# Projection with x as the moving operand, transposed q and k in memory, and attention by four heads and 128 queries, in a decoder layer

### What does this kernel compute?

```python
B, T, D = 4, 1024, 1024;  H, HKV = (16, 4);  DH = 64;  GROUP = 4
q = (x @ Wq).reshape(b, t, H, DH)
k = (x @ Wk).reshape(b, t, HKV, DH)
v = (x @ Wv).reshape(b, t, HKV, DH)
q = _apply_rope(q, sin, cos, half)
k = _apply_rope(k, sin, cos, half)
qg = q.reshape(b, t, HKV, GROUP, DH)
att = jnp.einsum('bthgd,bshd->bhgts', qg, k) / sqrt(DH)
att = softmax(where(causal, att, -inf))
y = jnp.einsum('bhgts,bshd->bthgd', att, v).reshape(b, t, d)
out = y @ Wo
# then
x = _layernorm(x + attention(x))
x = _layernorm(x + cross_attention(x, ctx))
x = _layernorm(x + feed_forward(x))
```

### Which lines change?

The projection now takes 512 rows of x at a time. The weights, laid out by the host in six pairs of 128-column blocks (v, k, four of q), are the standing operand and the transposed x the moving one, so its results come out transposed. The pairs are loaded and split one by one. q and k are rotated across partitions and stored transposed; only v is transposed back on TensorE. Attention loads q and k transposed, so that it no longer transposes or doubles them. Its unit is 128 queries of the four heads of a group: a row of scores (up to 1024 columns, two banks) is one maximum and one exponential, the combining of halves is gone, and one transpose job carries the same 128 keys of all four heads, as does the matmul with v. The scores have two rings of two banks, the transposes two banks (four before), the V products two (one before). The order on each engine is a written list in place of slots.

```diff
+    PAIRS = 2 + HKV
+    Q_TILES = 4
...
+    def load_q(self, sp, qT, group, t, v):
+        r = v % self.Q_TILES
+        rows = slice(group * GROUP * P, (group + 1) * GROUP * P)
+        sp.dma_start(self.qT[:, r].bitcast(F32), qT[rows, t * P:(t + 1) * P].rearrange("(h p) t -> p h t", p=P))\
+            .then_inc(self.q_loaded[r], 16)
+    def load_k(self, sp, kT, group, to=None):
+        to = self.kT if to is None else to
+        for half in range(2):
+            sp.dma_start(to[half * DH:(half + 1) * DH].bitcast(F32),
+                         kT[group * P:(group + 1) * P, :].rearrange("(s d) t -> d s t", d=DH)).then_inc(self.k_loaded, 16)
...
+        w_hi = sb("w_qkv_hi", [P, PAIRS, KD, 2, P], F32R)
+        w_lo = sb("w_qkv_lo", [P, PAIRS, KD, 2, P], F32R)
...
+        ps_x = [bank(f"ps_x{i}") for i in range(2)]
+        ps_v = [bank(f"ps_v{i}") for i in range(2)]
+        ps_w = [bank(f"ps_w{i}", 2) for i in range(2)]
...
+            def project(n, pair, k):
+                q = n * PAIRS + pair
                 if k == 0:
+                    after(pe, evacuated, q - 1)
+                if pair == 0:
+                    pe.wait_ge(xT_lo_ready, n * KD + k + 1)
+                if n == 0 and k % LATE == 0:
+                    pe.wait_ge(w_lo_ready, 2 * pair + k // LATE + 1)
+                for s, (w, xs) in enumerate(((w_hi, xT_hi), (w_lo, xT_hi), (w_hi, xT_lo))):
+                    for c in range(2):
+                        last = nc.tensor.matmul(ps_w[q % 2][:, c * BANK:(c + 1) * BANK], w[:, pair, k, c, :], xs[:, slot(n, k), :],
                                                 start=(k == 0 and s == 0), stop=(k == KD - 1 and s == 2))
                 if k == KD - 1:
                     last.then_inc(projected, 1)
+                elif pair == PAIRS - 1:
+                    last.then_inc(xT_used, 1)
...
+            def transpose_values(n):
+                pe.wait_ge(evacuated, n * PAIRS + VALUES + 1)
+                after(pe, lo_ready, (n - 1) * PAIRS + VALUES + 1)
+                for c in range(2):
+                    for t in range(TILES):
+                        last = nc.tensor.transpose(ps_v[c][:, t * P:(t + 1) * P].bitcast(F32R), vT_words[:, c, t * P:(t + 1) * P],
                                                    K.ident_r[:])
...
+            def rotate(q):
+                pool.wait_ge(evacuated, q + 1)
+                nc.gpsimd.tensor_tensor(product[:, 0, :], product[:, 0, :], product[:, 1, :], ALU.subtract)
+                nc.gpsimd.tensor_tensor(product[:, 2, :], product[:, 2, :], product[:, 3, :], ALU.add).then_inc(rotated, 1)
...
+class AttentionPlan:
+    TILES = (7, 0, 6, 1, 5, 2, 4, 3)
+    ORDER = {
+        "PE": "STVTSVTVTSVTVSTTVSVTVSSTVSTSVTVSTVTSTVTSVTVSVVTSSVTSTVSTSVTVSTTSVVTVTSVVSTSVTSTSVTSTSVTSVTSTVVVTSTSVVSTV",
+        "DVE": "LMRLLMLLMRLMLMLRMMLLMRMRLLMLLMLMLMLRMMLMRLLMRMLLMLRLMLRMLMRMLRMLMLMLMRRLLMMLLMLMLMRR",
+        "ACT": "HHEEHEHHEHYHEEHEHEYHEHHYEHHEYHEHHEEHEEHYEHHEHHEHYHEHEEHEEHHEHEHEYHHEYHEHEHEE",
+        "POOL": "NNANNNNNNNANNNNANANNNNNANNNNANNANNNNANNN",
+    }
+    BEHIND = dict(S=0, M=0, E=9, R=1, N=26, T=11, H=21, L=12, V=13, Y=6, A=10)
+    UNITS = len(TILES)
+    ROWS = UNITS * GROUP
+    JOBS = sum(t + 1 for t in TILES)
+    GROUPS = B * HKV
+    PER_GROUP = dict(S=ROWS, M=ROWS, E=ROWS, R=ROWS // 2, N=ROWS, T=JOBS, H=JOBS, L=JOBS, V=JOBS, Y=UNITS, A=UNITS)
+    def __init__(self):
...
+        S_RING, T_RING, O_RING, Q_RING, PT, Y_RING, STORE_BEHIND = 2, 2, 2, staging.Q_TILES, 8, 4, 10
...
+            def scores(n):
+                v, h = n // GROUP, n % GROUP
+                group, tt = plan.unit(v)
+                if h == 0:
+                    pe.wait_ge(q_loaded[v % Q_RING], (v // Q_RING + 1) * 16)
+                    if v % UNITS == 0:
+                        pe.wait_ge(k_loaded, (group + 1) * 32)
+                after(pe, exp_done, n - S_RING + 1)
+                banks = 1 + tt // CHUNK
+                for m in range(banks):
+                    first = m * BANK
+                    wide = max(min(width(n) - first, BANK), 2 * P)
+                    for part in range(2):
+                        nc.tensor.matmul(out[:, first:first + wide], qT[:, v % Q_RING, h, :],
+                                         kT[group % 2][:, part, first:first + wide],
+                                         start=(part == 0), stop=(part == 1 and m < banks - 1))
+                nc.tensor.matmul(out[:, width(n) - P:width(n)], K.ident_h[:], K.mask[:], start=False, stop=True)\
+                    .then_inc(s_done, 1)
+            def transpose(k):
+                v, j = plan.job(k)
+                if j == 0:
+                    pe.wait_ge(p_normed, GROUP * (v + 1))
+                after(pe, pT_lo_ready, k - T_RING + 1)
+                for h in range(GROUP):
+                    last = nc.tensor.transpose(ps_t[k % T_RING][:, h * P:(h + 1) * P].bitcast(F32R), prob_words[:, k % JOBS, h, :],
+                                               K.ident_r[:])
+                last.then_inc(p_transposed, 1)
+            def multiply(k):
+                v, j = plan.job(k)
+                group, tt = plan.unit(v)
+                if j == 0:
+                    after(pe, y_copied, v - O_RING + 1)
+                    if v % UNITS == 0:
+                        pe.wait_ge(v_loaded[group % 2], (group // 2 + 1) * 16)
+                pe.wait_ge(pT_lo_ready, k + 1)
+                for part, pT in enumerate((pT_hi, pT_lo)):
+                    last = nc.tensor.matmul(ps_o[v % O_RING][:], v_sb[:, group % 2, j].rearrange("p e d -> p (e d)"), pT[:, k % PT, :],
+                                            start=(j == 0 and part == 0), stop=(j == tt and part == 1))
+                last.then_inc(pv_done, 1)
...
+            def exponential(n):
+                v = n // GROUP
+                act.wait_ge(max_ready, n + 1)
+                if n % GROUP == 0:
+                    after(act, p_transposed, plan.end(v) - JOBS + 1)
+                nc.scalar.activation(probabilities(prob, n), ps_s[n % S_RING][:, 0:width(n)].rearrange("p (j k) -> p j k", k=P),
+                                     ACT.Exp, bias=neg_max[:, n % ROWS:n % ROWS + 1], accum_out=row_sum[:, n % ROWS:n % ROWS + 1])\
+                    .then_inc(exp_done, 1)
+            def split_high(k):
+                act.wait_ge(p_transposed, k + 1)
+                after(act, pv_done, k - PT + 1)
+                nc.scalar.activation(pT_hi[:, k % PT, :], ps_t[k % T_RING][:], ACT.Copy).then_inc(pT_hi_ready, 1)
+            def copy_y(v):
+                act.wait_ge(pv_done, plan.end(v) + 1)
+                after(act, y_ready, v - Y_RING + 1)
+                nc.scalar.activation(y_both[:, v % Y_RING, :], ps_o[v % O_RING][:], ACT.Copy).then_inc(y_copied, 1)
...
+            def maximum(n):
+                dve.wait_ge(s_done, n + 1)
+                nc.vector.tensor_reduce(neg_max[:, n % ROWS:n % ROWS + 1], ps_s[n % S_RING][:, 0:width(n)], axis=AX.X, op=ALU.max,
                                         negate=True).then_inc(max_ready, 1)
 
+            def reciprocal(m):
+                pair = slice(2 * m % ROWS, 2 * m % ROWS + 2)
+                dve.wait_ge(exp_done, 2 * m + 2)
+                nc.vector.reciprocal(factor[:, pair], row_sum[:, pair]).then_inc(factor_ready, 1)
+            def split_low(k):
+                dve.wait_ge(pT_hi_ready, k + 1)
+                nc.vector.tensor_tensor(pT_lo[:, k % PT, :], ps_t[k % T_RING][:], pT_hi[:, k % PT, :].bitcast(F32), ALU.subtract)\
+                    .then_inc(pT_lo_ready, 1)
...
+            def scale(n):
+                if n % 2 == 0:
+                    pool.wait_ge(factor_ready, n // 2 + 1)
+                row = probabilities(prob, n)
+                nc.gpsimd.tensor_scalar(row, row, factor[:, n % ROWS:n % ROWS + 1], 1.0, ALU.mult, ALU.mult).then_inc(p_normed, 1)
```

More of the change, by code:

```diff
@@ L204, in project_qkv @@
-        w_loaded = [sem(f"w_loaded{i}") for i in range(STAGE)]
+        bank = lambda name, n=1: ctx.enter_context(nc.psum_tensor(name, [P, n * BANK], F32))
+        NB = B * T // BANK
+        PAIRS = staging.PAIRS
+        PQ = NB * PAIRS
+        VALUES, KEYS, QUERIES = 0, 1, 2
+        TILES = BANK // P
+        LATE = 4
+        w_in, product = staging.weights, staging.product
+        w_hi = sb("w_qkv_hi", [P, PAIRS, KD, 2, P], F32R)
+        w_lo = sb("w_qkv_lo", [P, PAIRS, KD, 2, P], F32R)
@@ new lines, in project_qkv @@
+        cos_sb = sb("cos_sb", [P, T])
+        sin_sb = sb("sin_sb", [P, T])
+        with nc.sbuf_tensor("x_words", [P, TILES, D], F32R) as x_words:
+            x_words = x_words[:]
+        x_in = sb("x_in", [P, TILES, D])
+        xT_hi = sb("xT_hi", [P, KD + LATE, BANK], F32R)
+        xT_lo = sb("xT_lo", [P, KD + LATE, BANK], F32R)
+        with nc.sbuf_tensor("vT_words", [P, 2, BANK], F32R) as vT_words:
+            vT_words = vT_words[:]
+        vT = sb("vT", [P, 2, BANK])
+        split = sb("split", [P, 2, 2, BANK], F32R)
```

(203 more changed lines are left out.)

729 lines of the change are left out of this document (188 added, 541 removed).

### What did one profiled run look like?

One profiled execution on the slowest core, in us unless ns is written; L12 is line 12 of the kernel. 1 busy time (PEld: TensorE's weight loads), 2 busy tenths in 40 slices (PEclk: granted clock), 3 DMA queues, 4 the chain that ended last, 5 costly groups with the idle time before them and its releaser, 6 DMA issues. The chain is left out here.

```text
span 2668.8 us, 41701 instructions
## 1 busy us (share of the span) xinstructions
PE 2509.1 (94%) x14138; PEld 2038.9 (76%) x14153; DVE 1800.1 (67%) x3409; ACT 1307.3 (49%) x3163; POOL 993.6 (37%) x1362
## 2 busy tenths in 40 slices
PE   8999999979999999999999989999979999999797
PEld 6888888868777777777777767888868878788543
DVE  4333333349999999999999977644444656565698
ACT  3111111139888888988888872100132323231298
POOL 1222222226666666566666652111110101010297
PEclk9999999989999999999999999999989999999899
DMA  5333334332232223322222335443321222212265
GB/s 183 128 123 117 117 126 166 118 126 68 85 88 83 80 82 94 110 82 84 84 80 82 90 92 193 158 158 126 118 87 64 75 83 75 83 63 79 110 222 205
DMA packets 126720, 292.90 MB, mean 110 GB/s; under 512 B 10288, under 2 KB 34096, under 8 KB 126512
## 3 DMA queue, kind: packets, MB, share of 16 engines
q1 hardware_dynamic: 126512, 290.23, 32.5%
HBM read 155.98 MB, written 117.44 MB: 102 GB/s over the span
## 5 line engine op out<-in xcount | busy, mean ns | idle before, releaser
L966 POOL TENSOR_SCALAR prob<-prob,factor 128x512 f32<-128x512 f32 (+3 forms) x768 | 434.1, 584 | 374.2 <-DVE factor L912 374.2
L840 ACT ACTIVATE prob<-ps_s,neg_max 128x512 f32<-128x512 f32 (+3 forms) x768 | 484.6, 631 | 76.1 <-DVE neg_max L888 75.6
L746 PE MATMUL ps_s<-kT,qT 128*128 128x512 f32 (+2 forms) x1536 | 464.4, 385 | 11.5 <-ACT prob L840 9.4
L888 DVE TENSOR_REDUCE neg_max<-ps_s 128x1 f32<-128x512 f32 (+3 forms) x768 | 420.9, 548 | 76.5 <-PE ps_s L751 54.1
L923 DVE TENSOR_TENSOR pT_lo<-ps_t,pT_hi 128x512 fp32r<-128x512 f32 (+2 forms) x640 | 382.1, 598 | 5.1 <-ACT pT_hi L853 5.1
L853 ACT ACTIVATE pT_hi<-ps_t 128x512 fp32r<-128x512 f32 (+2 forms) x640 | 368.4, 576 | 29.1 <-PE ps_t L787 23.6
L787 PE MATMUL ps_t<-ident_r,prob_words 128*128 128x128 f32 x2304 | 302.3, 241 | 45.9 <-DVE pT_lo L923 43.1
L787 PEld LDWEIGHTS ps_t<-ident_r,prob_words 128*128 128x128 f32 x2304 | 260.9, 141 | 85.8 <-DVE pT_lo L923 49.2
L802 PE MATMUL ps_o<-pT_hi,v_sb 128*128 128x512 f32 (+2 forms) x640 | 264.4, 413 | 1.3 <-ACT y_both L859 1.3
L369 ACT ACTIVATE split<-rot 128x1536 fp32r<-128x1536 f32 x32 | 47.6, 1488 | 442.9 <-POOL rot L462 442.9
L746 PEld LDWEIGHTS ps_s<-kT,qT 128*128 128x128 f32 x1536 | 234.2, 192 | 15.0 <-issue 11.3
(11 more groups left out here) (186 smaller groups left out, 4894.5 us busy)
## 6 DMA issues: line engine op xcount, KB each, us to landing
qkv<-split SPq DMA_DIRECT2D x32, 1536.0 KB, 6.3
qk_sb<-qkv SPq DMA_DIRECT2D x15, 2560.0 KB, 10.2
x_in<-x SPq DMA_DIRECT2D x64, 512.0 KB, 3.4
x_in<-in_x SPq DMA_DIRECT2D x32, 512.0 KB, 7.1
y_low<-y_both SPq DMA_DIRECT2D x128, 128.0 KB, 2.4
yT<-y_sb SPq DMA_DIRECT2D x128, 128.0 KB, 2.3
x_res<-in_x SPq DMA_DIRECT2D x32, 512.0 KB, 3.6
x<-x_res SPq DMA_DIRECT2D x32, 512.0 KB, 2.6
```

The lines of the kernel that those rows point to most:

```text
L746: last = nc.tensor.matmul(out[:, 0:wide], qT[:, parity, tt * P:(tt + 1) * P], kT[:, group, part, first:first + wide], start=(part == 0), s ...
L840: nc.scalar.activation(prob[c][:, parity, i, first:first + width], ps_s[n % S_RING][:, 0:width], ACT.Exp, bias=neg_max[:, parity, p:p + 1] ...
L888: nc.vector.tensor_reduce(neg_max[:, parity, p:p + 1], ps_s[n % S_RING][:, 0:width], axis=AX.X, op=ALU.max, negate=True).then_inc(max_read ...
L966: nc.gpsimd.tensor_scalar(row, row, factor[:, parity, p:p + 1], 1.0, ALU.mult, ALU.mult).then_inc(p_normed, 1)
```

### What were the times without the change?

| | |
|---|---|
| median of 3 runs | 2669.71 us (2665.95 to 2686.43) |
| profiled execution, its own time | 2670.56 us |
| its span | 2668.8 us, granted TensorE clock 0.966 |
| PE / PEld busy | 2509.1 us (94%) / 2038.9 us (76%) |
| DVE busy | 1800.1 us (67%) |
| ACT busy | 1307.3 us (49%) |
| POOL busy | 993.6 us (37%) |
| DMA | 292.90 MB, mean 110 GB/s |

### What was predicted before the run?

PE was taken to bound the projection and to remain the limit in attention. 2670 - 97 (PE's attention work) + 7 (v) - 5 (start) + 7 (rings) = 2582, about 2580 us, between 2525 and 2640 us.

### Faster or slower?

Slower: a run takes 3.5% more time than it did.

The changed kernel takes 2768.1 us (median of 4 runs, 2764.3 to 2771.9) against 2667.8 us of the kernel before: ratio 1.035, 95% interval 1.030 to 1.040. It is slower by 3.5%, where 2580 us were forecast.

The account below looks back on a forecast made before the run.

Parts of the forecast that it names:

- I count the stage as unchanged: Projection: bound by PE, 2304 matmuls kept, 64 transposes of v added (7 us), some 5 us perhaps regained at the start.
- plus 2 us: Projection: 7 us added for transposes of v, 5 us regained at the start by loading weights pair by pair.
- The reversal that the prediction named: Attention: rings of two make PE idle 17% instead of 6%, kernel about 2700 us; slower by over 1%: 0.04.
- 97 of TensorE's work: Attention: PE loses 90 us of q and k transposes and 14 us of V products, gains 7 us of scores.
- 7 for the rings: Attention: with two transpose banks instead of four, splits can queue behind 1024-column operations; 6% idle kept, 7 us added.
- the transposes of q and k: Attention: 71.3 us of PE time in 800 us, 90 us over the stage, all of it removed.
- a mere condition: Attention: DVE must follow for PE's saving to count; its lost work was put at 15 to 20% of it.

### Why was the prediction wrong?

**The main cause, which the prediction did not have: the projection's stores run on four of the sixteen DMA engines, out of a single buffer.** The change stores rotated q and k with transfers of 4 x 32 x 512 elements. They ran at 102 GB/s and a DMA share of 0.26 (the mean busy share of the sixteen), so the 1 MB of a pair of 128-column blocks took some 10 us. They leave from one split buffer, where the kernel before had two, and with this buffer being refilled in between, a pair took 15.0 us where TensorE needs 11.3. With the same bytes in the same 2 KB rows cut into transfers of 32 x 2 x 512, and nothing else altered, the kernel took 2607.0 us instead of 2768.1 (0.978 of the kernel before), and the first scores came at 588 us instead of 757. With as many transfers of the same size but of shape 2 x 32 x 512 it took 3182 us (one run), at a share of 0.13. So neither 2 KB rows nor the number of transfers is the cause, but the size of the outermost index: 4 gave a quarter of the engines, 2 an eighth, and with 32 they were mostly 6 to 9 tenths busy. The Trainium skill, page "DMA: Bandwidth & Descriptors", section "Why a DMA increments its semaphore by 16 and not by 1", has such a rule: the number of engines is the largest up to 16 that divides the slowest dimension of both sides, and a transfer whose descriptors the hardware makes (these are the profile's "hardware_dynamic" ones) takes the lowest-numbered ones. The traces agree in the numbers of engines, 0.26 and 0.13, and in that more transfers of such a shape gained nothing; they do not name the engines.

**How an off-path store came to hold TensorE.** The projection took 177 us more (756 against 579): TensorE idled 137 us more and was busy 40 us more, 7 of them for the added transposes of v, the rest at a lower clock. A store's bandwidth looked free: DMA was at a share of 0.34 in the projection of the kernel before. But a store releases its buffer, the buffer releases ScalarE (492 us of waits for stores in the changed kernel), and in ScalarE's fixed order the splits of the next x, which TensorE needs, stand behind these (56 us of waits). The loads of x stand in SyncE's list behind the stores (73 us). At the end the backlog is paid once more: TensorE ended the projection at about 722 us, the last split of a result began at 751.6 us, and the scores started at 756.6, 34 us of waiting. TensorE also lost clock. It was granted 0.89 of full speed over this stage against 0.99 before; after a wait of 10 us for x the granted clock was 0.50 for some 5 us, which is the level of 1.2 GHz in place of 2.4, and pairs of matmuls started 0.85 us apart where they start 0.45 us apart at 1.00. The Trainium skill, page "TensorE: Matmul & The Clock Gate", section "Part 1: The HAM clock gate", names these two levels and says that an idle array falls to the lower; the trace agrees. Letting each half of the split wait only for its own stores brought 100 of the 177 us back with the stores as slow as ever (2669.9 us, 1.001 of the kernel before). What a second buffer would bring back was not measured.

**The step that failed** was, of the projection, "I count the stage as unchanged"; it took 177 us more. The step rested on TensorE's matmul count, which is right: 2304 matmuls as before and 64 transposes more, and with the stores mended the stage takes 588 us against 579, where plus 2 us were forecast. What the step passed over was every other chain of the stage, with the shape of the new stores and the one buffer in place of two, though both stand in the changed kernel's code. The reversal that the prediction named (short PSUM rings in attention) was not the one that came: in the kernel with mended stores TensorE did not wait for the low split in steady attention at all. It waited 42 us in 750 for the scaled rows of GpSimd.

**Attention came out near the forecast, in part by luck.** The stage was forecast 90 us shorter (97 of TensorE's work less 7 for the rings) and is 79 us shorter, 75 with mended stores. The forecast booked it on TensorE, most of it on the transposes of q and k, 117 ns each. But 768 additional transposes in the new attention cost 23 us by the stage (952 against 929) and nothing that the ratio resolves (0.9787 against 0.978), not 90: less idle time and a higher granted clock (0.98 against 0.95 over the stage) took up the rest. 192 additional VectorE operations, 131 us at 685 ns each, cost 50 us (979 against 929), and both together 79 us (1008.5), a little more than the whole gain. The runs fit a stage that TensorE at 94% and VectorE at 93% held together, in which the relief of VectorE, which the forecast treated as a mere condition, carried the greater part. This share is not shown cleanly: the added VectorE operation also delays the low split for which TensorE waits, and only some 100 of the 172 us that VectorE lost in busy time were put back. That ScalarE or the new order gave much beside them is not borne out: with both engines reloaded, and ScalarE's work left out as the change has it, nothing of the gain was left.

**The sum, as the profiled executions give it:** 2668.8 + 8.6 (projection) - 75.0 (attention) + 1.7 (the rest) is 2604.1 us, the kernel with mended stores. The shape of the stores adds 168.6 us to the projection, and attention and the rest are 4.8 us shorter in that execution: 2767.9 us.

### What carries over to other kernels?

When a change turns a layout around, write down the shape of every transfer with its outermost index: here 4 kept it on a quarter of the DMA engines and 2 on an eighth, and more transfers of the same shape did not help. For each single buffer, add the time to fill it and the time to empty it and hold the sum against the pace of the busiest engine; a store off the path becomes the path when the sum is longer. And do not price work on an engine that is 94% busy at its nominal time, not even where no second engine is as full: 90 us of transposes put back on TensorE cost 23 us with VectorE at 80% and 30 us with VectorE loaded as well.

### What did the runs show of the hardware that was not expected?

Transfers with an outermost index of 2 did not add up however many were in flight (share 0.13, 51 GB/s), as if all went over the same two DMA engines. Stores of 128 KB in rows of 2 KB with 32 outermost kept the engines 6 to 9 tenths busy but moved mostly 160 to 350 GB/s, where the wide store and load of the kernel before moved mostly 200 to 440. Added TensorE work came with a higher granted clock in attention, 0.99 in place of 0.96 between 700 and 1100 us; on another chip the same addition, made to the kernel with VectorE's work, raised the whole kernel's clock from 0.964 to 0.968.
